# The cross-block butterfly of a gate/up stage in steps of 1024 columns in place of 2048

## What was changed

A step of levels 2 to 4 takes one pair of blocks (1024 columns: two units of 512 tokens) in place of two neighbouring pairs (2048 columns). There are 96 steps in place of 48, still at most one to a unit, so that a group's steps reach over twice as many units. A spill still carries two neighbouring blocks and their two partners; it is planned at every second level-4 step, on the block pair that this step completes.

```diff
     def level_pairs(k):
...
-                for c in range(half // 2):
-                    out.append((lv, c, base + 2 * c, base + half + 2 * c))
+                for c in range(half):
+                    out.append((lv, c, base + c, base + half + c))
         return out
+
+    def slot1(k):
+        c = (k % 24) * 1024
+        return RING[:, c:c + 1024]
...
             if lv == 4:
                 c4 += 1
-                after = 3 * (n // 2) + 8
-                plan.setdefault(min(after, NT - 1), []).append((c4, c, ka))
-                plan[min(after, NT - 1)].append((c4, c + 4, kb))
+                if c % 2 == 1:
+                    after = min(3 * (n // 2) + 8, NT - 1)
+                    plan.setdefault(after, []).append((c4, c // 2, ka - 1))
+                    plan[after].append((c4, c // 2 + 4, kb - 1))
...
                 lv, c, ka, kb = PAIRS[n]
-                A, B = slots2(ka), slots2(kb)
+                A, B = slot1(ka), slot1(kb)
                 v.drain()
                 v.tensor_tensor(A, A, B, op=ALU.add)
                 v.drain()
```

## The program it belongs to

```
h = layernorm(x) * (1 + cb) + sb
gate = act_quant(h) @ weight_quant(w_gate).T        # (8192 tokens, 8192)
up   = act_quant(h) @ weight_quant(w_up).T
inter = silu(gate) * up
# fwht: for h in 1, 2, 4, ..., 4096: (a, b) -> (a + b, a - b); then / sqrt(8192)
x = x + gb * (act_quant(fwht(inter)) @ weight_quant(w_down).T)
```

## The kernel as it stood

| what | value |
|---|---|
| time, median of 3 runs | 3718.83 us (3702.36 to 3721.14) |
| profiled execution: its own time | 3753.36 us |
| profiled execution: span of the slowest core (core 3) | 3751.5 us |
| spans of the other cores | 3673.8 to 3742.8 us |
| TensorE busy | 3092.8 us (82%) |
| VectorE busy | 1774.1 us (47%) |
| ScalarE busy | 1259.1 us (34%) |
| DMA, mean over the span | 220 GB/s |

### Profiler output for the unedited kernel

How to read it: one execution, slowest core, us unless ns; L and a number is a source line. 1 busy time by engine, 2 the same in 40 slices (tenths; PEclk the granted TensorE clock), 3 DMA queues, 4 the chain that set the end, 5 groups by cost and what they waited for, 6 DMA issues and landing times. The chain is left out here.

```text
span 3751.5 us, 47426 instructions; the slowest of 8 cores (3673.8 to 3751.5 us)
## 1 busy us (share of the span) xinstructions
PE 3092.8 (82%) x18938; PEld 1797.7 (48%) x18938; DVE 1774.1 (47%) x1648; ACT 1259.1 (34%) x1402; POOL 0.2 (0%) x4
## 2 busy tenths in 40 slices
PE   6179999999778786999912999899999990489899
PEld 2134444446667676444411444344344440378788
DVE  4840012221121227555567466566556546876751
ACT  2054453434353446211113444444453440111100
POOL 0000000000000000000000000000000000000000
PEclk9578999999889778999955999999999995699999
DMA  9567888887998683666532666967977846465754
GB/s 305 202 213 227 269 276 283 274 286 237 258 273 230 209 250 103 228 224 224 191 134 72 221 212 213 270 219 216 275 220 228 253 154 229 135 204 199 248 180 158
DMA packets 217705, 825.46 MB, mean 220 GB/s; under 512 B 14608, under 2 KB 104720, under 8 KB 139664
## 3 DMA queue, kind: packets, MB, share of 16 engines
q1 hardware_dynamic: 209040, 788.87, 65.7%
q10 hardware_dynamic: 8448, 33.56, 3.0%
HBM read 730.09 MB, written 92.27 MB: 219 GB/s over the span
## 5 line engine op out<-in xcount | busy, mean ns | idle before, releaser
L538 PE MATMUL PS<-AR 128*128 128x512 bf16 x4608 | 1037.8, 390 | 26.1 <-DVE AR L758 12.4
L1243 PE MATMUL PS<-AR 128*128 128x512 bf16 x4096 | 917.2, 383 | 17.8 <-DVE AR L1376 17.8
L538 PEld LDWEIGHTS PS<-AR 128*128 128x128 bf16 x4608 | 459.8, 100 | 602.9 <-issue 139.1
L1243 PEld LDWEIGHTS PS<-AR 128*128 128x128 bf16 x4096 | 404.0, 99 | 555.0 <-issue 109.0
L749 DVE TENSOR_TENSOR AR<-AR 128x2048 bf16<-128x2048 f32 x64 | 150.0, 2353 | 778.3 <-ACT AR L386 778.3
L1296 PE MATMUL PS<-AR 128*128 128x256 bf16 x4096 | 464.3, 278 | 48.6 <-DMA AR<-tD 31.1
L1296 PEld LDWEIGHTS PS<-AR 128*128 128x128 fp8e4 x4096 | 407.5, 100 | 104.3 <-issue 50.8
L391 ACT ACTIVATE AR<-AR 128x2048 f32<-128x2048 f32 x192 | 372.7, 1943 | 179.1 <-DMA AR<-wdP 127.5
L569 PE MATMUL PS<-AR 128*128 128x256 bf16 x3072 | 373.1, 289 | 35.0 <-ACT AR L410 25.4
L1155 ACT ACTIVATE AR<-AR,ppt 128x2048 int16<-128x2048 f32 x192 | 376.1, 1987 | 35.1 <-DMA AR<-wgP 34.2
L569 PEld LDWEIGHTS PS<-AR 128*128 128x128 bf16 x3072 | 317.7, 104 | 89.5 <-issue 37.0
(11 more groups left out here) (137 smaller groups left out, 1858.4 us busy)
## 6 DMA issues: line engine op xcount, KB each, us to landing
AR<-wgP SPq DMA_DIRECT2D x128, 1024.0 KB, 7.4
AR<-wuP SPq DMA_DIRECT2D x128, 1024.0 KB, 8.9
AR<-wdP SPq DMA_DIRECT2D x128, 1024.0 KB, 11.0
AR<-wmP SPq DMA_DIRECT2D x96, 1024.0 KB, 9.3
AR<-wP SPq DMA_DIRECT2D x64, 1024.0 KB, 9.9
AR<-tD SPq DMA_DIRECT2D x64, 1024.0 KB, 6.7
uscr<-AR SPq DMA_DIRECT2D x64, 512.0 KB, 11.8
AR<-uscr ACTq DMA_DIRECT2D x16, 2048.0 KB, 23.5
```

The lines of the kernel that those rows point to most:

```text
L538: mm = t.matmul(bank, wt[:, ci * 128:(ci + 1) * 128], mv[:, ci * 1024 + half * 512:ci * 1024 + half * 512 + 512], start=(k == 0), stop=(k ...
L1243: mm = t.matmul(bank[:, :], w[:, ci * 128:(ci + 1) * 128], H2Q[:, ci * 1024 + h * 512:ci * 1024 + h * 512 + 512], start=(ci == 0), stop=(c ...
```

## Forecast, written ahead of the run

The prediction took TensorE to set the pace in the gate/up stage, waiting 42.2 us for VectorE's product. It summed 3719 - 30 (wait removed) + 2 (longer end) to about 3690 us, 8 times in 10 between 3666 and 3714.

## Measured

New time over old: 0.9853, so faster.

The changed kernel takes 3668.58 us (median of 4 runs, 3659.47 to 3677.62) against 3719.98 us for the kernel before beside it: the ratio on record, 0.9853, has a 95% interval of 0.9819 to 0.9887, so the kernel is faster by about 1.5% (the two medians alone give 0.9862, 51.4 us). The profiled execution took 3660.59 us with a span of 3658.8 us on its slowest core (core 5).

What follows compares the result with a forecast made beforehand.

Steps and rivals of the forecast that it cites:

- The spills in SyncE's queue make the gate tiles late, and spreading them helps.: Gate/up stage: ScalarE's conversion lacks gate tiles for 34.2 us because SyncE issues loads and spills in one queue.
- Four transfers hold the queue for about 6.3 us, half of 12.63.: SyncE's queue: four spill transfers between two loads, not eight, about 6.3 us instead of 12.63, which four loads can hide.
- VectorE's burst in a unit halves.: Gate/up stage: VectorE's burst in a unit was to go from 2 x 2.29 to about 2 x 1.23 us.
- 12 of the 42.2 us of wait stay, 30 go.: TensorE's wait for VectorE's product in the gate/up stage: 12 us left because the same bytes must pass, 30 taken off.
- The strongest way to no gain, that the transfers crowd the loads however they are spread.: Gate/up stage: transfers themselves, not their order, hold up loads; 42 us stay, ending near 3723 us; no separate chance given.
- The bare steps at the end add about 2 us.: End of the gate/up stage: eight short steps (19.7 us) replace four long ones (18.3 us) before the first spill; about 2 us added.

## Looking back

### Why the prediction was right in its direction and too small in its size

The main cause of the gain: in the bursts, the stretches behind each group of 16 blocks in which its steps and spills are done, the work beside TensorE is spread over twice as many units. That ends two delays at once: weight loads queued behind eight spill transfers in SyncE's queue, and a VectorE that took 19.57 us for two units which TensorE does in 15.54. TensorE's wait for VectorE in the gate/up stage fell from 35.2 to 2.7 us, and the stage from 1044.8 to 997.7 us (medians of the cores). The prediction took 30 us off the stage and added 2 at its end; the stage gave 47.1.

- *The spills in SyncE's queue make the gate tiles late, and spreading them helps.* Right. Bunching them again behind two loads, with the short steps kept, took the stage from 997.7 to 1031.8 us; having GpSimd issue those bunches, so that no load stands behind a spill, brought it to 1006.7 us. In the kernel before, one issue held SyncE for 11.71 us, about as long as a spill took from issue to landing (11.8 us, median). The Trainium skill, "DMA: Bandwidth & Descriptors", section "Issuing engines are not separate DMA queues", says that issuing from several engines saves only the sequencer's issue time, usually small beside the transfer; for that issue it was not small.
- *Four transfers hold the queue for about 6.3 us, half of 12.63.* Wrong as a size: the four sets of a burst took 3.60, 9.46, 14.56 and 12.63 us, together 40.25, where the two bunches before took 12.63 and 26.24, together 38.87. The prediction read the first bunch, behind which ScalarE waited only 1.2 us for a gate tile; the wait of 12.1 us came behind the second. What held was the consequence: a block's loads go out between two sets, so that ScalarE's longest wait for a gate tile fell to 3.8 us, while all its waits for them fell only from 34.2 to 25.5 us.
- *VectorE's burst in a unit halves.* Right (2 x 2.29 to 2 x 1.23 us), but the sum gave it no time. This is the step that failed: the prediction laid VectorE's lateness on the late gate tiles alone. The trace of the kernel before already showed both causes. Of TensorE's 42.2 us of wait, 24.2 lie in three waits of 10.19, 7.57 and 6.44 us. Each of these ended about 5 us after ScalarE got a gate tile that it had waited 8.3 to 12.1 us for. The other eleven, 18.0 us, are short, and the first of them ended at 2337 us, before the first spill was issued at 2339. With the spills spread and the long steps kept, 18.6 us of wait stayed (median of the cores), in pieces of at most 4.4 us, and the stage stood at 1022.1 us.
- *12 of the 42.2 us of wait stay, 30 go.* This is the term of the sum that was mis-sized. On the slowest core the wait fell to 5.6 us, so 36.6 went: the 12 us left over had no row behind them. With the spills spread alone 18.6 us of wait stayed, with VectorE's steps spread too 2.7 (medians of the cores). To that came 13.6 us for which the sum had no term: the gate/up and Hadamard matmuls were busy 1052.4 us before and 1038.8 us after. Behind the wait of 10.19 us the Hadamard took 2.05 in place of 1.02 us and the next unit's matmuls 8.89 in place of 7.07, with the granted clock at its lower level (0.50, 1.2 GHz), and slow matmuls stood behind some of the short waits too (8.76 us behind 1.94 us of waiting).
- *The strongest way to no gain, that the transfers crowd the loads however they are spread.* It didn't happen: with a DMA share of 0.89 over 130 us of the changed kernel's first burst TensorE didn't pause, and its one wait behind that stretch was 2.49 us. Of the 34 us that bunching costs, 9 were still there when GpSimd issued the bunches; whether they come from the transfers is not shown.
- *The bare steps at the end add about 2 us.* Right for the steps: 52.7 us became 55.3 us between the last gate/up matmul and the first load of the spilled data, on the slowest core of each profile. But it cost TensorE nothing that shows: its first down matmul came 145.4 us behind the last gate/up matmul before and 145.3 us after (medians of the cores).

The smaller step is not itself the cause. A kernel with steps of 2048 columns, placed in every second unit, and four spill transfers behind a load took 0.9841 (0.9817 to 0.9865) of the time before, as good as the change.

### What to carry to other kernels

Where a helper engine does extra work in bursts, compare its time from one result to the next over the burst with the pace of the engine that it feeds: if it is longer (19.57 against 15.54 us here), spread the work until the mean fits. A single longer unit did no harm here (8.21 us against TensorE's 7.77, with 7.32 us in the next). Look in the same burst at what stands in the queue ahead of the next load. Sort the waits by length before laying them on one cause, and count the slower matmuls behind a stall with it: here 13.6 us came on top of 36.6 us of wait.

### What the runs showed of the hardware that was not expected

The time of issuing a DMA isn't fixed. Spill issues of the same 512 KB took 0.43 to 11.71 us inside one bunch of eight in the kernel before, with the DMA engines busy throughout (share 1.06 over that bunch). GpSimd, with short steps and bunches of the same size, issued eight in 5.95 to 6.88 us; but its spills then took 26.7 us from issue to landing, against 11.6 us when SyncE issued the same bunches (medians, on one core of each).
